# Three PSUM banks for the row-maximum chunks, two for the scores, and another order of the steps in a unit

**Trace summary.** One profiled execution on the slowest core, in us unless ns is written; L12 is line 12 of the kernel. 1 busy time (PEld: TensorE's weight loads), 2 busy tenths in 40 slices (PEclk: granted clock), 3 DMA queues, 4 the chain that ended last, 5 costly groups with the idle time before them and its releaser, 6 DMA issues. The chain is left out here.

```text
span 4374.7 us, 75816 instructions
## 1 busy us (share of the span) xinstructions
PE 3552.3 (81%) x20578; PEld 1801.5 (41%) x20578; DVE 2874.6 (66%) x5580; ACT 1911.4 (44%) x3907; POOL 1932.9 (44%) x2024
## 2 busy tenths in 40 slices
PE   4689989899989898998989898989898987314555
PEld 2244444444444444444444444444444443103343
DVE  2567677776767676767676767676767674486443
ACT  2064546454545454555555555545454544001111
POOL 5144535444444445353536262626262621006776
PEclk8699999999999999999999999999999998557667
DMA  3415252626152525252535352535252521203333
GB/s 78 62 42 107 72 105 67 110 64 110 59 112 51 117 59 116 61 107 69 105 72 102 74 102 74 102 74 100 70 107 62 112 69 37 79 24 100 114 109 89
DMA packets 262616, 365.91 MB, mean 84 GB/s; under 512 B 93627, under 2 KB 195627, under 8 KB 249808
## 3 DMA queue, kind: packets, MB, share of 16 engines
q1 hardware_dynamic: 245840, 321.95, 34.4%
q0 software_dynamic: 16384, 39.09, 3.1%
HBM read 219.04 MB, written 151.58 MB: 85 GB/s over the span
## 5 line engine op out<-in xcount | busy, mean ns | idle before, releaser
L1065 DVE TENSOR_REDUCE mx<-MX 128x1 f32<-128x512 f32 (+3 forms) x2432 | 1529.7, 656 | 619.9 <-PE MX L639 382.2
L772 ACT ACTIVATE PR<-ES 128x512 f32<-128x512 f32 (+2 forms) x2688 | 1336.5, 539 | 1192.2 <-PE ES L605 1184.6
L636 PE MATMUL MX<-KS,QS 96*128 96x512 bf16 (+3 forms) x3072 | 980.8, 344 | 214.3 <-DVE mx L1065 208.5
L605 PE MATMUL ES<-QS,KS 99*128 99x512 bf16 (+3 forms) x3072 | 963.1, 340 | 76.3 <-issue 59.1
L888 POOL TENSOR_SCALAR_AFFINE_SELECT PR<-PR 128x512 f32<-128x512 f32 x512 | 343.6, 671 | 1352.7 <-ACT PR L772 1349.3
L623 PE MATMUL OB<-PR,VS 128*32 128x512 f32 (+3 forms) x6144 | 703.5, 531 | 36.4 <-POOL PR L888 36.3
L636 PEld LDWEIGHTS MX<-KS,QS 96*128 96x128 bf16 x3072 | 303.2, 100 | 820.9 <-DVE mx L1065 579.9
L605 PEld LDWEIGHTS ES<-QS,KS 99*128 99x128 bf16 x3072 | 294.0, 100 | 332.2 <-issue 134.5
L639 PE MATMUL MX<-causal,ident 128*128 128x128 bf16 x2048 | 411.2, 226 | 0.0
L1395 ACT ACTIVATE gotT<-TP 128x256 f32<-128x256 f32 x128 | 49.1, 383 | 571.4 <-PE TP L1366 568.7
L623 PEld LDWEIGHTS OB<-PR,VS 128*32 128x32 f32 x6144 | 166.8, 147 | 271.1 <-issue 208.8
(11 more groups left out here) (150 smaller groups left out, 4787.4 us busy)
## 6 DMA issues: line engine op xcount, KB each, us to landing
parts_d<-parts SPq DMA_DIRECT2D x64, 768.0 KB, 5.1
QS<-parts_d SPq DMA_DIRECT2D x384, 128.0 KB, 7.7
KS<-parts_d SPq DMA_DIRECT2D x384, 128.0 KB, 8.4
vmem<-vrow SPq DMA_DIRECT2D x128, 256.0 KB, 2.1
xh<-in_x SPq DMA_DIRECT2D x16, 1024.0 KB, 6.9
VS<-vmem SPq DMA_DIRECT2D x64, 256.0 KB, 3.3
xr<-in_x SPq DMA_DIRECT2D x32, 512.0 KB, 4.1
gh<-vmem SPq DMA_DIRECT2D x32, 512.0 KB, 5.1
```

The costliest lines, as they stand in the source:

```text
L605: mm = nc.tensor.matmul(ES[:, g % 3, w * x:w * x + w], KS[0:AROWS, q, h0 + x, P * j:P * j + P], QS[0:AROWS, q, h0 + x, t0:t0 + w], start=T ...
L636: mm = nc.tensor.matmul(MX[:, c % 2, w * x:w * x + w], QS[0:SROWS, q, h0 + x, P * i:P * i + P], KS[0:SROWS, q, h0 + x, s0:s0 + w], start=T ...
L772: nc.scalar.activation(PR[:, n % 3, h0:h0 + nh, 0:w], src, ACT.Exp).then_inc(s_exp, 1)
L1065: nc.vector.tensor_reduce(mx[:, h0:h0 + nh, i, s0 // HALF], MX[:, c % 2, 0:nh * w].rearrange("p (a b) -> p a b", b=w), AX, ALU.max)\
```

**Old kernel.**

| | before |
|---|---|
| median of 3 runs | 4370.88 us (4367.06 to 4371.99) |
| profiled execution, its own time | 4376.43 us |
| its span | 4374.7 us |
| mean granted TensorE clock | 0.90 |
| PE busy | 3552.3 us (81%) |
| DVE busy | 2874.6 us (66%) |
| ACT busy | 1911.4 us (44%) |
| POOL busy | 1932.9 us (44%) |
| attention units, first to last score matmul | 197.0 to 3682.2 us |

**Task.**

```python
scores = einsum('bhtd,bhsd->bhts', q, k) * scale
scores = where(causal, -inf, scores)
attn = softmax(scores, axis=-1)
seq_out = einsum('bhts,bhsd->bhtd', attn, v)
...
mem = (seq_out + gated * mem_val) @ out_w.T + out_b   # gated: from line features of x, a cumulative sum over t
x = x + mem
x = x + experts(layernorm(x))                         # sinkhorn gates, top k, gather, matmul, scatter
```

**Patch.** The eight banks are dealt anew: ES has two and not three, MX has three and not two. A score group waits for the exponential two groups back, a chunk for the reduction of the last chunk in its bank, three back (36 chunks divide by 3). In a unit the order was score 0, chunk, score 1, piece, score 2, chunk, score 3, values of the unit before, then pieces and chunks in turn. It is now scores 0 and 1, two chunks, a piece, the values, scores 2 and 3, then pieces and chunks in turn. The number and shape of instructions stay as they are.

```diff
+MX_BANKS = 3
+MX_BANK = [c % MX_BANKS for c in range(NCH)]
+
+
+def last_in_bank(c):
+
+    return max(n for n in range(-NCH, c) if MX_BANK[n % NCH] == MX_BANK[c])
...
-        ES = pb("ES", [P, 3, HALF])
+        ES = pb("ES", [P, 2, HALF])
         OB = pb("OB", [P, HALF])
-        MX = pb("MX", [P, 2, HALF])
+        MX = pb("MX", [P, MX_BANKS, HALF])
...
             groups = len(unit_groups(*UNITS[u]))
+            steps += [("scores", b, k) for k in range(1, min(groups, 2))]
             next_chunk()
-            steps += [("scores", b, k) for k in range(1, min(groups, 2))]
+            next_chunk()
             next_piece()
-            steps += [("scores", b, k) for k in range(2, min(groups, 3))]
-            next_chunk()
-            steps += [("scores", b, k) for k in range(3, groups)]
             steps.append(("values", b, 0))
+            steps += [("scores", b, k) for k in range(2, groups)]
             while rest or chunks:
                 next_piece()
                 next_chunk()
...
-                    if not (isinstance(b, int) and GROUPS_B * b + g < 3):
-                        pe.wait_ge(s_exp, GROUPS_B * b + (g - 2))
+                    if not (isinstance(b, int) and GROUPS_B * b + g < 2):
+                        pe.wait_ge(s_exp, GROUPS_B * b + (g - 1))
                     for x in range(nh):
-                        mm = nc.tensor.matmul(ES[:, g % 3, w * x:w * x + w], KS[0:AROWS, q, h0 + x, P * j:P * j + P],
+                        mm = nc.tensor.matmul(ES[:, g % 2, w * x:w * x + w], KS[0:AROWS, q, h0 + x, P * j:P * j + P],
...
-                if not (isinstance(b, int) and b == 0 and q == 0 and c < 2):
-                    pe.wait_ge(s_mxd, QUADS * NCH * b + (NCH * q + c - 1))
+                free = NCH * q + last_in_bank(c) + 1
+                if not (isinstance(b, int) and QUADS * NCH * b + free <= 0):
+                    pe.wait_ge(s_mxd, QUADS * NCH * b + free)
...
-                    mm = nc.tensor.matmul(MX[:, c % 2, w * x:w * x + w], QS[0:SROWS, q, h0 + x, P * i:P * i + P],
+                    mm = nc.tensor.matmul(MX[:, MX_BANK[c], w * x:w * x + w], QS[0:SROWS, q, h0 + x, P * i:P * i + P],
```

More of the change, by code:

```diff
@@ L631, in chunk @@
                     pe.wait_ge(s_load[q], 32 * len(Q_PART) * (b + 1))
-                if not (isinstance(b, int) and b == 0 and q == 0 and c < 2):
-                    pe.wait_ge(s_mxd, QUADS * NCH * b + (NCH * q + c - 1))
+                free = NCH * q + last_in_bank(c) + 1
+                if not (isinstance(b, int) and QUADS * NCH * b + free <= 0):
+                    pe.wait_ge(s_mxd, QUADS * NCH * b + free)
                 diagonal = s0 + w == (i + 1) * P
                 for x in range(nh):
-                    mm = nc.tensor.matmul(MX[:, c % 2, w * x:w * x + w], QS[0:SROWS, q, h0 + x, P * i:P * i + P],
+                    mm = nc.tensor.matmul(MX[:, MX_BANK[c], w * x:w * x + w], QS[0:SROWS, q, h0 + x, P * i:P * i + P],
                                           KS[0:SROWS, q, h0 + x, s0:s0 + w], start=True, stop=not diagonal)
                     if diagonal:
-                        mm = nc.tensor.matmul(MX[:, c % 2, w * (x + 1) - P:w * (x + 1)], ident16[:, :], causal[:, :],
+                        mm = nc.tensor.matmul(MX[:, MX_BANK[c], w * (x + 1) - P:w * (x + 1)], ident16[:, :], causal[:, :],
                                               start=False, stop=True)
@@ L770, in exps @@
                     act.wait_ge(s_es, GROUPS_B * b + g + 1)
-                    src = ES[:, g % 3, 0:nh * w].rearrange("p (a b) -> p a b", b=w)
+                    src = ES[:, g % 2, 0:nh * w].rearrange("p (a b) -> p a b", b=w)
                     nc.scalar.activation(PR[:, n % 3, h0:h0 + nh, 0:w], src, ACT.Exp).then_inc(s_exp, 1)
@@ L1065, in chunk @@
                 nc.vector.tensor_reduce(mx[:, h0:h0 + nh, i, s0 // HALF],
-                                        MX[:, c % 2, 0:nh * w].rearrange("p (a b) -> p a b", b=w), AX, ALU.max)\
+                                        MX[:, MX_BANK[c], 0:nh * w].rearrange("p (a b) -> p a b", b=w), AX, ALU.max)\
                     .then_inc(s_mxd, 1)
```

**Forecast.** The prediction took TensorE to bound the kernel: 4,370.9 - 165 (chunk banks) + 192 (scores) gave about 4,398 us. It forecast 4,395 us, 8 in 10 between 4,290 and 4,470, slower by over 0.2% at 0.52.

**Effect.** The edit cost 0.79% of the run time.

| | before | changed |
|---|---|---|
| median | 4369.78 us (4367.06 to 4371.99, 4 runs) | 4402.78 us (4401.33 to 4409.31, 4 runs) |
| ratio, with 95% interval | | 1.0079 [1.0061, 1.0096] |
| span of the profiled execution | 4374.7 us | 4400.0 us |
| first to last score matmul | 197.0 to 3682.2 us | 189.1 to 3709.4 us |

The kernel became 33 us (0.8%) slower by the medians; the two profiled executions are 25.3 us apart. What was added lies in attention: the part from the first score matmul to the values behind the last grew from 3,485.8 to 3,521.3 us (start to start), 35.5 us. Of that, 20 us lie in the 14 middle batches (222.7 and 224.1 us each), 8 in the first and 7 in the last. The first score came 7.9 us earlier, and what follows attention took 692 us before and 690 us after.

What follows compares the result with a forecast made beforehand.

Steps and rivals of the forecast that it cites:

- What bounds: Middle of attention: TensorE sets the pace, busy 900 of 1,000 us, VectorE 708, ScalarE 512, at granted clock 0.96.
- The gain at the chunks: TensorE's wait for a chunk bank not yet reduced by VectorE: a third bank removes some 80% of 208.5 us, -165 us.
- the opening chunks: The 46 chunks at the start, paced by VectorE: with long VectorE pieces they keep the rest of the 208.5 us wait.
- The loss at the scores: Unit boundaries without a second TensorE piece: about 0.6 us stand each, 182 us at wide units plus 10 at narrower ones.
- The mask: Values stand closer behind the mask, but two chunks and a piece cover it; no time was added.
- The strongest way to faster: Pieces or chunks cover half of the unit boundaries: new wait 90 us, time 4,300 us; faster by over 0.2% had chance 0.38.

**Why the prediction was right.**

The main cause of the slowdown: the change trades TensorE's waits for chunk banks, 173 us less, for waits for score banks, 207 us more, with 2 us in everything else of attention. Each is start-to-start time: from the start of one matmul to the start of the next, less what the same pair of shapes usually needs in these kernels. The attention part grew from 3,485.8 to 3,521.3 us; 8 us before it and 2 us behind it came off, which gives the 25 us between the profiled executions (33 us between the medians). The new wait comes from the order together with two score banks, and not from the banks alone: with the new banks and the old order the kernel took 4,269.2 us, 134 us less than the changed one and 2.4% less than before (ratio 0.976 [0.9736, 0.9784]).

**What bounds.** The prediction took TensorE as the bound, with the wait for chunk banks as its largest loss. That held: the granted clock was 0.96 in the same stretch (1,000 to 2,000 us) before and after, the instructions are the same, and the time moved with what TensorE waited for.

**The gain at the chunks.** It was put at 165 us, 80% of a 208.5 us wait. The wait in the profile fell by 127 us, to 81.6, which is 61%; in start-to-start time the fall is 173 us, from 314 to 141, which is 55%. So the share of 80% was wrong on either base, and the size came out near by luck: the profile's 208.5 us understates what was to be had, and the share overstates what the bank takes of it. (With the usual time of a pair taken from the two kernels alone the fall is about 145 us; the forecast lies between.) Taking the third chunk bank away from the changed kernel cost 195 us (4,598.0 us), so the gain needs the bank.

One part of this step was wrong: the opening chunks, which run ahead of the first score, were to keep their wait, because VectorE paces them. From the first chunk to the first score took 37.1 us before and 30.4 us after, and in every kernel with three chunk banks it took 30.4 to 30.5 us, in every one with two 36.7 to 37.2. The first batch of attention then took 221.6 us and not 213.4, but that is the order's doing: with the new banks and the old order it took 213.5 us.

**The loss at the scores.** It was put at 192 us: where a wide unit (384 or 512 columns) lacks a second TensorE piece, its scores 2 and 3, one chunk and scores 0 and 1 of the next unit stand in a row at the boundary, score 1 waits for the exponential of score 3, and 1.59 us are filled with only 0.9 to 1.0 us of work. Measured, the median from score 2 to the next score 1 is 1.57 us, and 18 wide boundaries a batch hold the wait (19 were counted). Time before scores rose by 207 us: 176 of it at the wide boundaries ((13.4 - 2.4) x 16, or 0.61 us at each, where about 0.6 was forecast), some 12 at three narrow ones (10 forecast), and the remaining 19 us were not in the forecast. The mechanism was tested three ways. With two chunk banks in both, a third score bank cut the 1.57 us to 1.08. The values moved behind scores 2 and 3 took the wait at those places down from 13.4 to 4.9 us a batch and the kernel to 4,327.2 us. Exponentials of half the columns took the changed kernel down by 68 us, to 4,335.0, and left the kernel with the same banks and the old order where it was (4,277.7 against 4,269.2).

The Trainium skill names this shape of trace: in "Perfetto Trace Analysis", section "Optimization Strategy", a bubble that repeats on the engine that should be saturated can mean too few buffers for the next tile. The trace agrees, with one addition: here the same two score banks were nearly enough in one order (52.2 us of idle time for ScalarE) and short in the other (86.6 us, and 162 us more start-to-start).

**The mask.** Values wait for GpSimd's mask on the diagonal block, and were said to be covered behind it. Nearly: that wait of TensorE rose from 36.3 to 49.1 us. Its row before:

```profile
PE OB L623 <- POOL PR L888: 36.3, 18, 2.3
```

**The strongest way to faster**, that other work covers half of the boundaries, was to give 4,300 us. It didn't happen; 18 places a batch waited. But the prediction added gains and losses as if they were independent, and the runs show that they aren't: with two chunk banks in the new order, giving up a score bank cost 162 us before scores and 43 us in the end (4,554.6 and 4,598.0 us), while the time before chunks fell by 90 us. That fits a VectorE that catches up while TensorE waits for ScalarE; no run isolates it. The gain depends on the rest as well: with the old order the new banks took only 129 us from the time before chunks, not 173. So a net of 27 us forecast against 33 measured, a small difference of two large terms, is closer than its working deserves: the loss was right in mechanism and size, the gain in mechanism only.

What stays open is the 57 us between the two orders with halved exponentials. In the account of their attention parts, 69 us apart, 73 us are before scores, 18 the other way before chunks, and 14 in the rest and the pieces; no run takes those apart.

**What to carry to other kernels.**

Banks and order are one choice: price a deal of PSUM banks by the tightest place of the order, here the seam between two units, where the piece that normally separates them is missing. Count a stall of TensorE from start to start of its matmuls, not from its idle rows, which hide 0.16 us of each wait behind a 512-column matmul. And when a wait is taken away, expect a part of it to turn up at the next engine that TensorE waits for: of 142 us saved before scores by moving the values, and 132 us by halving the exponentials, 67 and 70 us were left in the attention part as a whole.

**What the runs showed of the hardware.**

Bf16 matmuls of 512 columns, each with its own weight load, start 0.22 us apart and last 0.38 us in the records, at a granted clock of 0.96. In the Trainium skill, "TensorE: Matmul & The Clock Gate", sections "Single matmul latency" and "Back-to-back issue gap", (398 + N)/2.4 and N/2.4 + 2.5 ns at the higher clock give 379 and 216 ns for 512 columns. The trace agrees with both, 0.38 and 0.22 us. The second section gives its formula for isolated matmuls, and 131 ns for a sustained stream of pairs of weight load and matmul; the matmuls here are such pairs, and the trace does not agree with the 131 ns, but shows 0.22 us. The difference of 0.38 and 0.22 us is the shadow in which a wait doesn't show.

The stretch from the first chunk to the first score holds the same 119 recorded matmuls in the kernels below, at different granted clocks:

| kernel | chunk banks | us | granted clock | VectorE busy us |
|---|---|---|---|---|
| before | 2 | 37.1 | 0.56 | 31.2 |
| new order, old banks | 2 | 36.7 | 0.59 | 30.9 |
| changed | 3 | 30.4 | 0.66 | 27.9 |
| old order, new banks | 3 | 30.5 | 0.66 | 27.9 |
| changed, values behind scores 2 and 3 | 3 | 30.5 | 0.61 | 27.9 |

With three banks the stretch took the same time at 0.61 and at 0.66, and at 0.59 with two banks it took 6 us more. So here the third bank made the stretch shorter, and not the clock.
